# A 16-head attention layer in quads of four heads, with one transpose bank and projection pieces between transposes

### Which function is being tuned?

```python
q = hidden_state @ Wq + bq
k = encoder_hidden_state @ Wk + bk
v = encoder_hidden_state @ Wv + bv
scores = jnp.einsum('bkgld,bksd->bkgls', q, k) * scale + mask
attn = jax.nn.softmax(scores, axis=-1)
out = jnp.einsum('bkgls,bksd->bkgld', attn, v)        # 32 query heads of 16 features, 8 key heads
```

### What was edited?

The 16-head layer becomes a function of its own, `mha_attention`. Its scores take four heads at once, each on its own 32 rows, in banks 0 to 3; the queries are copied once by GpSimd and no longer masked. All transposes go through bank 4, and ScalarE and VectorE empty it in turn with one copy of 300 columns each. Key and value projections are cut into single contraction steps (`UNITS`) that stand ahead of each head's transposes. In the 32-head layer the key chunks, the value chunks and the copies around them come earlier by one quad. The core of the diff (`there(q, first)` is true for quads that exist):

```diff
-def attention(core, name, after):
+def mha_attention(core, name, after):
...
+    UNITS = [[("k", n // 4, n % 4) for n in (2 * slot, 2 * slot + 1)] for slot in range(8)]
+    UNITS += [[("v", n // 4, n % 4) for n in part_] for part_ in
+              ((0, 1), (2,), (3,), (4, 5), (6,), (7,), (8, 9), (10, 11))]
...
+        def scores(t, q, first):
+            u, c = q // 4, q % 4
...
+            pe.wait_ge(k_ready.sem, k_ready.at(t, 4 * u + c + 1))
+            if q or not first:
+                pe.wait_ge(scores_masked.sem, scores_masked.at(t, 4 * q))
+            for n in range(4):
+                a = slice(32 * n, 32 * n + 32)
+                pe.matmul(bank[n][0:L, 0:S], qs[u][a, c, :], kT[u][a, c, :], start=True, stop=True).then_inc(scores_ready.sem, 1)
...
+        def transposes(t, q, n, first):
+            h = 4 * q + n
+            pe.wait_ge(probs_ready.sem, probs_ready.at(t, h + 1))
+            if h or not first:
+                if n % 2 == 0:
+                    pe.wait_ge(copied_by_dve.sem, copied_by_dve.at(t, h // 2))
+                else:
+                    pe.wait_ge(copied_by_act.sem, copied_by_act.at(t, h // 2 + 1))
+            for j in range(3):
+                mm = pe.transpose(bank[4][:, j * L:(j + 1) * L], pr[h % 8][0:L, j * P:(j + 1) * P], ident[0:L, 0:L])
+            mm.then_inc(probs_transposed.sem, 1)
+        def step(t, q, first, last):                     # TensorE
+            u = q // 4
+            if q < QUADS:
+                scores(t, q, first)
+            if there(q - 2, first):
+                weighted(t, q - 2)
+            for n in range(4):
+                if q < QUADS and not (last and u):
+                    for what, c, k in UNITS[4 * (q % 4) + n]:
+                        (key_part if what == "k" else value_part)(t, u + 1, c, k)
+                if there(q - 1, first):
+                    transposes(t, q - 1, n, first)
...
+            if q < QUADS:                                # VectorE's step
...
+                for n in range(4):
+                    k = 4 * q + n
...
+                    dve.tensor_tensor_reduce(out=sm[n][0:L], in0=bank[n][0:L, 0:S], in1=nmask[u][0:L],
...
+                dve.wait_ge(exp_ready.sem, exp_ready.at(t, 4 * q + 4))
+                dve.reciprocal(rden[0:L, 4 * q:4 * q + 4], den[0:L, 4 * q:4 * q + 4]).then_inc(reciprocal_ready.sem, 1)
...
+                for n in range(4):
...
+                    dve.tensor_scalar(p, p, rden[0:L, h:h + 1], None, ALU.mult).then_inc(probs_ready.sem, 1)
+            if more and q % 4 == 3:
+                value_chunk(t, u + 1, 1)
+            copy(1)
...
+            if more and q % 4 == 2:
+                value_chunk(t, u + 1, 0)
+            copy(3)
+            if more and q % 4 == 3:
+                value_chunk(t, u + 1, 2)
...
+            if q < QUADS:                                # ScalarE's step
+                for n in range(4):
...
+                    act.activation(pr[k % 8][0:L, 0:S], sm[n][0:L], ACT.Exp, bias=nmx[0:L, k:k + 1],
+                                   scale=-1.0, accum_out=den[0:L, k:k + 1]).then_inc(exp_ready.sem, 1)
+            copy(0)
+            if q < QUADS and q % 4 < 2 and not (last and u):
+                keys(t, u + 1, 2 * (q % 4))
+            copy(2)
+            if q < QUADS and q % 4 < 2 and not (last and u):
+                keys(t, u + 1, 2 * (q % 4) + 1)
```

In `gqa_attention` (TensorE's step, then ScalarE's; VectorE's value copies and reciprocal move in the same way):

```diff
                 if q % 8 == 2:
-                    values(t, u, 0, first)
+                    values(t, u, 1, first)
                 if q % 8 == 3:
-                    values(t, u, 1, first)
-                if q % 8 == 4:
                     values(t, u, 2, first)
                 if not (last and u):
+                    if q % 8 == 4:
+                        keys(t, u + 1, (0,))
                     if q % 8 == 5:
-                        keys(t, u + 1, (0, 1))
+                        keys(t, u + 1, (1, 2))
                     if q % 8 == 6:
-                        keys(t, u + 1, (2,))
-                    if q % 8 == 7:
                         keys(t, u + 1, (3,))
             transposes((2, 3))
+            if q < QUADS and q % 8 == 1:
+                values(t, u, 0, first)
...
             exponential(0)
+            copy(0)
             exponential(1)
-            copy(0)
+            if q < QUADS and q % 8 == 7 and not (last and u):
+                keys(t, u + 1)
...
             copy(2)
-            if q < QUADS and q % 8 == 7 and not (last and u):
-                keys(t, u + 1)
```

More of the change, by code:

```diff
@@ L1399, in step @@
                 dve.reciprocal(rden[0:L, c:c + 32], den[0:L, c:c + 32]).then_inc(reciprocal_ready.sem, 1)
+            masked_scores(3)
+            copy(3)
+            if q < QUADS and q % 8 == 3:
+                values(t, u)
             if q % 8 == 4:
-                if q < QUADS:
-                    values(t, u)
                 if there(q - 12, first):
@@ L1566, in attention @@
     Wq = r.take(C, D)
[L1567 to L1582, removed]
+    Wk = r.take(C, D)
+    Wv = r.take(C, D)
+    Wo = r.take(C, D)
@@ L1583, in attention @@
+    vec = r.take(26, C)
+    w_end = r.at
+    qT = r.take(C, T)
+    told = norm_signals(core, name)
+    norms = [Norm(core, told, u, 0, 2 * u, 2 * u + 1).memory(r) for u in range(2)]
     over = r.at
     ctxt = [r.take(C, S) for _ in range(2)]
-    kT = [r.take(KC, S) for _ in range(2)]
-    raw = r.take(S) if gqa else None
+    kT = [r.take(C, S) for _ in range(2)]
     nmask = [r.take(S) for _ in range(2)]
-    qm = [r.take(NQ, C, L) for _ in range(2)]
-    vs = [r.take(3, NQ if gqa else 4, 32 if gqa else P) for _ in range(2)]
@@ L1590, in attention @@
-    pr = [r.take(S) for _ in range(8)]
-    pT = [r.take(3, 4, L) for _ in range(4)]
+    vs = [r.take(3, D) for _ in range(2)]
+    qs = [r.take(C, L) for _ in range(2)]
+    pr = [r.take(3 * P) for _ in range(8)]
+    pT = [r.take(3, 4, L) for _ in range(2)]
     nmx, den, rden, carry = (r.take(H) for _ in range(4))
[L1593 to L1607, removed]
+    masks = r.take(B * S // 4).bitcast(MASK)
+    r2 = Region(core.arena, over)
+    fc = r2.take(C, F)
+    pj = r2.take(F // P, D)
+    hid = [r2.take(F // P, N) for _ in range(2)]
+    left = start + 3 * C * D
+    behind = G // 2
+    yq = [v.rearrange("p a b -> p (a b)")[:, 0:C * N].rearrange("p (c n) -> p c n", c=C) for v in vs]
@@ L1637, in attention @@
-    weighted_sum, attention_ready = s("weighted_sum", SUMS), s("attention_ready", 2 if gqa else 8)
+    q_sum, q_ready, q_normed = s("q_sum", 2), s("q_ready", 8), s("q_normed", 8)
+    ctx_in, mask_in = [s(f"ctx{u}", 16) for u in range(2)], s("mask", 16)
+    mask_ready, q_copied = s("mask_ready", 2), s("q_copied", 2)
+    k_sum, v_sum, k_ready, v_ready = s("k_sum", 8), s("v_sum", 6), s("k_ready", 8), s("v_ready", 6)
+    zeroed = s("zeroed", 8)
+    scores_ready, scores_masked, exp_ready = s("scores", H), s("scores_masked", H), s("exp", H)
@@ L1648, in spans, with there @@
         return [(a + k * step, min(b, a + (k + 1) * step)) for k in range(n)]
[L1653 to L1659, removed]
[3 rows of a table removed]
-    TURNED = (2, 3, 4, 7) if gqa else (2, 3)
-    def there(h, first):
-        return h < H and (h >= 0 or not first)
     def turns(eng, step):
-        for k in range(H):
-            step(0, k, True, False)
+        for q in range(QUADS):
+            step(0, q, True, False)
         with eng.Fori(1, TURNS - 1) as t:
[L1676 to L1679, removed]
-    def sync(sp):
[L1683 to L1689, removed]
+            for q in range(QUADS):
+                step(t, q, False, False)
+        for q in range(QUADS + 2):
+            step(TURNS - 1, q, False, True)
+    def there(q, first):
+        return q < QUADS and (q >= 0 or not first)
+    def sync(sp):
+        core.load_weights(sp, after, spans(start, left, 2) + spans(left, w_end, 2),
+                          lambda a, b: dram[name + "_w"][:, a - start:b - start], lambda k: weights.sem)
+        every = dram["mask2"].rearrange("b s -> (b s)").unsqueeze(0).broadcast_to([L, B * S])
+        sp.dma_start(masks[0:L], every).then_inc(mask_in.sem, 16)
         def loads(t, b, u, first):
@@ L1707, in sync @@
                 loads(t, sp.snap(2 * t + u), u, False)
[L1708 to L1714, removed]
+        sp.wait_ge(attention_ready.sem, attention_ready.at(TURNS))
+        for v, n, done in ((fc, "L2_fc", fc_in), (pj, "L2_pj", proj_in)):
+            src = dram[n].rearrange("p (a b) -> p a b", b=v.shape[2])
+            q = v.shape[1] // 4
+            for j in range(4):
+                sp.dma_start(v[:, q * j:q * j + q], src[:, q * j:q * j + q]).then_inc(done.sem, 16)
     def tensor(pe):
-        if not gqa or after:
-            core.wait_before(pe, after)
+        core.wait_before(pe, after)
         pe.wait_ge(weights.sem, weights.at(1))
@@ L1740, in tensor @@
-        if gqa:
-            if not after:
-                pe.wait_ge(core.input_head.sem, core.input_head.at(1))
```

(175 more changed lines are left out.)

350 lines of the change are left out of this document (80 added, 270 removed), and 3 rows, old and new, of the table PROJECT.

### What does the profiler show before the change?

One profiled execution on the slowest core, in us unless ns is written; L12 is line 12 of the kernel. 1 busy time (PEld: TensorE's weight loads), 2 busy tenths in 40 slices (PEclk: granted clock), 3 DMA queues, 4 the chain that ended last, 5 costly groups with the idle time before them and its releaser, 6 DMA issues.

```text
span 3307.8 us, 54593 instructions
## 1 busy us (share of the span) xinstructions
PE 2962.5 (90%) x18304; PEld 2313.1 (70%) x18304; DVE 1982.4 (60%) x4864; ACT 1394.6 (42%) x3713; POOL 705.3 (21%) x484
## 2 busy tenths in 40 slices
PE   6888888868999999689999999999989789999986
PEld 6555555756888888586555555699989668888866
DVE  2777777338899999523454455500100588999993
ACT  0777777543343333253444444513221223333332
POOL 0010110014444444201000010000000244444440
PEclk9999999978999999799999999999999789999998
DMA  2100000213322223200000000300000333322230
GB/s 99 34 22 32 21 32 12 121 35 93 86 86 88 85 86 100 77 25 18 19 18 18 18 26 10 124 18 0 0 0 22 125 92 86 90 86 85 85 110 26
DMA packets 96306, 182.78 MB, mean 55 GB/s; under 512 B 10138, under 2 KB 87514, under 8 KB 92862
## 3 DMA queue, kind: packets, MB, share of 16 engines
q1 hardware_dynamic: 96190, 181.28, 17.6%
HBM read 171.34 MB, written 9.90 MB: 55 GB/s over the span
## 4 chain that ended last, share of the span: by engine, by line
PE 67%; issue 13%; DVE 13%; ACT 4%; POOL 1%; DMA 1%; DVEq 0%; SPq 0%; ACTq 0%; POOLq 0%
PE psum L467 17%; PE psum L272 11%; PE psum L1882 5%; PE psum L1765 5%; PE psum L1820 4%; PE psum L1783 4%; PE psum L1260 3%; DVE psum L666 3%; PE psum L458 2%; PE psum L474 2%; PE psum L1828 2%; DVE arena L689 2%; PE psum L248 2%; DVE arena L681 2%; PE psum L1272 2%
## 5 line engine op out<-in xcount | busy, mean ns | idle before, releaser
L467 PE MATMUL psum<-arena 128*128 128x200 f32 x4096 | 785.6, 351 | 84.9 <-DVE arena L845 33.3
L467 PEld LDWEIGHTS psum<-arena 128*128 128x128 f32 x4096 | 732.8, 200 | 173.3 <-issue 109.0
L1064 POOL TENSOR_TENSOR arena<-arena 128x800 f32<-128x800 f32 x256 | 455.6, 1780 | 512.3 <-DVE psum L666 512.2
L681 DVE TENSOR_TENSOR_SCAN arena<-arena,psum 128x808 f32<-128x808 f32 x256 | 470.1, 1836 | 59.6 <-PE psum L458 46.8
L272 PE MATMUL psum<-arena 128*128 128x200 f32 (+1 forms) x2048 | 351.6, 334 | 22.1 <-DMA arena<-L_w 20.3
L272 PEld LDWEIGHTS psum<-arena 128*128 128x128 f32 x2048 | 348.8, 191 | 23.1 <-DMA arena<-L_w 20.3
L1461 ACT ACTIVATE arena<-arena 100x361 f32<-100x361 f32 x512 | 299.9, 588 | 118.5 <-DVE arena L1372 113.2
L1046 POOL TENSOR_TENSOR arena<-arena 128x800 f32<-128x800 f32 x80 | 139.7, 1746 | 829.3 <-DVE arena L689 670.5
L2117 ACT ACTIVATE arena<-arena 100x361 f32<-100x361 f32 x256 | 153.1, 598 | 334.3 <-DVE arena L1978 332.3
L1372 DVE CUSTOM_DVE_ANT_0 arena<-psum,arena 100x361 f32<-100x361 f32 x512 | 254.2, 530 | 39.0 <-issue 34.6
L1978 DVE CUSTOM_DVE_ANT_0 arena<-psum,arena 100x361 f32<-100x361 f32 x256 | 135.6, 530 | 231.3 <-issue 231.2
(11 more groups left out here) (128 smaller groups left out, 4241.5 us busy)
## 6 DMA issues: line engine op xcount, KB each, us to landing
arena<-v_rows SPq DMA_DIRECT2D x512, 202.0 KB, 3.2
arena<-ctxT SPq DMA_DIRECT2D x32, 722.0 KB, 4.3
arena<-L_w SPq DMA_DIRECT2D x8, 1152.0 KB, 16.0
arena<-L_w SPq DMA_DIRECT2D x8, 1024.0 KB, 9.8
v_rows<-arena SPq DMA_DIRECT2D x32, 202.0 KB, 2.1
arena<-L_fc SPq DMA_DIRECT2D x4, 1024.0 KB, 7.9
arena<-L_pj SPq DMA_DIRECT2D x4, 1024.0 KB, 15.8
arena<-xT SPq DMA_DIRECT2D x4, 800.0 KB, 9.9
```

The costliest lines, as they stand in the source:

```text
L467: mm = pe.matmul(chunk(bank, j), m.W[n][:, k, c * P:(c + 1) * P], src[:, k, :], start=k == 0, stop=k == C - 1)
L681: dve.tensor_tensor_scan(m.ring[n % 4].rearrange("p j e -> p (j e)"), m.we[:, cc].rearrange("p j e -> p (j e)"), m.kv, 0.0, ALU.mult, ALU. ...
L1064: pool.tensor_tensor(sv, sv, rb, ALU.mult).then_inc(sem("r_states"), 1)
```

### How long did it take before?

| | |
|---|---|
| median of three runs | 3314.48 us |
| profiled execution, its own time | 3309.64 us |
| span of the profile | 3307.8 us, 54593 instructions |
| mean granted TensorE clock | 0.956 |
| TensorE matmul, weight load | 2962.5 us (90%), 2313.1 us (70%) |
| VectorE, ScalarE, GpSimd | 1982.4 us (60%), 1394.6 us (42%), 705.3 us (21%) |
| scores of the 32-head layer | 72.5 to 592 us |
| scores of the 16-head layer | 1524.4 to 2115.7 us |

### Did it help?

Change in run time: -3.0%.

The changed kernel takes 3215.34 us (median of four runs, 3212.33 to 3217.80) against 3315.01 us for the kernel before, measured beside it. The ratio is 0.9696, with a 95% interval of 0.9679 to 0.9713. The time is 99.7 us shorter; the prediction was 3260 us, with a range of 3205 to 3300. So the time lies inside the range, near its lower end, and the gain is nearly twice the one forecast.

What follows compares the result with a forecast made beforehand. The prediction took TensorE to bound the 16-head stage and ScalarE to pace the 32-head quads. It summed 3314 - 45 + 12 - 16, with some further gain, to 3260 us, range 3205 to 3300.

Steps and rivals of the forecast that it cites:

- The bound of the 16-head stage: 16-head stage: TensorE bounds it, busy for 585 of 596 us at the full clock.
- the relief: 16-head stage: four heads' scores together take 0.87 us, relieving TensorE of about 2 us in each quad.
- The chain through the single transpose bank: 16-head stage: transposes wait for copies of one bank; quads of 8.3 us with key pieces, 8.8 and 9.8 with values.
- the normalisation: 16-head stage, in the chain: four normalisations of 0.43 us each, ending with the reciprocal near 5.9 us.
- the last term, the value quads: 16-head stage: quads with value pieces take 8.8 and 9.8 us.
- the fifteen batches with projections: 16-head stage: 35 us a batch against 38, so fifteen batches give back 45 us.
- The last batch: 16-head stage: with no pieces to fill the chain, it loses some 12 us.
- The step that failed: 32-head stage: keys a quad ahead remove about 16 us of waits at batch boundaries.
- the wait of the boundary scores for the key copy: 32-head stage, batch boundary: scores wait 1.26 us in the case shown, 17 us in all.
- ScalarE paces the ordinary quads at 3.75 us: 32-head stage: ScalarE was taken to set the length of the quads, 3.75 us.
- the further gain that was allowed for: Some unsized gain where TensorE's queue runs ahead of the forecast chain, taking the sum to 3260 us.
- The way to the other side that was named: 16-head stage: one-bank chain costs 1 us more every quad, 64 us in all, giving 3325 us; chance of slower 0.08.

### Why was the prediction right in direction and range, and its gain too small by nearly half?

**The main cause.** The change takes two loads off two critical paths, and the gains add: with the new 16-head layer alone the kernel took 3261.9 us, with the 32-head part alone 3259.3, with both 3215.3, against 3307 to 3315 for the kernel before. In the 16-head stage the cause is that four heads' scores run at once on 32 rows each: with that alone undone (128 rows, one head after another) the kernel took 3273.4 us, 58 more, and the stage 623.4 us, as much as before the change. In the 32-head stage it is mainly the new order of ScalarE's copies, of which only one half was priced: its scores took 519.9 us before and 477.8 after, but 507.5 with the transpose copy alone put back behind the second exponential, and 539.9 with the key copy alone put back to the end of the quad. The value chunks and VectorE's order, which moved as well, were not undone apart.

**The bound of the 16-head stage was read rightly, the relief a little too large.** It was said that TensorE bounds this stage, and that four scores together relieve it by 2 us a quad. TensorE was busy for 585 of 596 us. The four scores measure 0.87 us together, and 2.59 us for the same eight matmuls on 128 rows, so the relief is 1.7 us: the 0.79 us a head behind the forecast are busy times that overlap, while in the kernel before it is 0.6 to 0.7 us from the start of a head's scores to TensorE's next work. The Trainium skill ("TensorEngine Tiling (Array Packing)", Theoretical Speedup) gives up to 4 times for a contraction of at most 32 rows; the trace here gives 3.0 times (2.59 over 0.87).

**The chain through the single transpose bank was right in its order and 0.2 to 0.7 us a quad too long.** Forecast were quads of 8.3, 8.3, 8.8 and 9.8 us; measured 8.11, 8.04, 8.53 and 9.12. One term that was mis-sized is the normalisation: four were taken as four times 0.43 us, while four in a row took 1.36 us in the timeline, 0.34 each. The quad's largest error is in the last term, the value quads. So the fifteen batches with projections gave 72 us (575.0 to 502.7) where 45 were forecast; the batch before was also 38.3 and not 38 us. Putting all pieces ahead of the first transposes shows that the pieces do fill the bank's round trips: the kernel then took 3343 us, 128 more, some 100 of them (an estimate from its quads at full clock) for the bare round trips. That a chain and not TensorE's load alone sets the quad is borne out too: 128-row scores add 1.72 us of work a quad and only 0.96 us of time.

**The last batch cost more than forecast, at a low clock.** A loss of 12 us was forecast for the batch that has no pieces. It lost 19.5 us (43.95 against 24.41). Its quads take 8.8 us, three transposes 0.73 us in place of 0.42, and the granted clock of the stretch is 0.59 of 2.4 GHz, so for most of it the 1.2 GHz level; TensorE had waited 2.62 us for a copy when the first long matmuls came. The prediction took all of the stage at the 2.4 GHz level that the kernel before showed. No run takes clock and chain apart, but with 128-row scores one quad of the last batch ran at the full clock and took 7.49 us, with more score work in it. By that an estimate for the clock's part is 1.3 us in a quad of 8.8, some 5 us over the four quads. The rest, not taken apart further, would be the chain without pieces and the tail behind the last scores.

**The step that failed is the 32-head stage: 16 us forecast, 42 measured.** The prediction saw the wait of the boundary scores for the key copy (1.26 us in the case shown, 17 us in all) and counted that alone; the 15 boundaries gave 21 us, and the other quads, which had no term, as much again. It said that ScalarE paces the ordinary quads at 3.75 us, which was wrong: ScalarE sat idle for 0.72 us in most of them, waiting for VectorE's next masked scores, and was busy for 78 of 100 us. What paced them was a loop over three engines: first exponential, second exponential, copy of the first transpose, transposes of the next heads, scores of the next quad, masked scores, and the next first exponential. In the timeline of the kernel before (the scores stand at 306.07 us):

```profile
303.78 0.60 ACT L1461 ACTIVATE arena<-arena 100x361 f32<-100x361 f32 x1 [1.59 <-DVE arena L1372]
...
304.38 0.58 ACT L1461 ACTIVATE arena<-arena 100x361 f32<-100x361 f32 x1
...
304.96 0.40 ACT L1473 ACTIVATE arena<-psum 128x300 f32<-128x300 f32 x1
...
305.41 0.73 PE L1260 MATMUL psum<-arena 100*128 100x100 f32 x6 [0.74 <-ACT arena L1473]
...
306.96 0.53 DVE L1372 CUSTOM_DVE_ANT_0 arena<-psum,arena 100x361 f32<-100x361 f32 x1
...
307.53 0.60 ACT L1461 ACTIVATE arena<-arena 100x361 f32<-100x361 f32 x1 [0.72 <-DVE arena L1372]
```

Each of these steps starts within 0.1 us of the end of the one ahead of it, so there is no slack on the way round, and the distances from start to start make the period: 0.60 + 0.58 + 0.45 + 0.66 + 0.89 + 0.57 = 3.75 us. The change puts the copy ahead of the second exponential, 0.5 us earlier, and six of the seven ordinary quads fall to 3.42 to 3.71 us; undoing that swap alone brings back 3.75 us and 29.7 us of the stage. The swap is in the diff, in two lines beside the key copy, and had no term in the sum. That the time still came out inside the range, 10 us above its lower end, is owed to the range's width on that side and not to this step: the further gain that was allowed for was TensorE's queue running ahead in the 16-head stage.

**The parts of the 32-head change need each other.** With the key copy alone put back to the end of ScalarE's order the stage took 539.9 us, 62 more than the change and 20 more than before it. The boundary quad grew to 5.16 us as a reading by waits would have it, but behind the wait, now 1.71 us, matmuls ran at nearly half speed and the granted clock over 100 us was 0.89. So all that the change does in this stage besides the swap is worth 12 us with the old order of the transpose copy (519.9 to 507.5 us), while the place of the key copy alone is worth 62 us with the new order, of which the longer boundaries make 22. The Trainium skill ("TensorE: Matmul & The Clock Gate", What's actually happening) says that the clock follows how busy TensorE has been; the trace agrees so far as the low clock stands behind waits, of 1.71 us here and of 2.62 us in the last batch of the 16-head stage.

**How the sum closes.** The terms forecast gave 3314 - 45 + 12 - 16 = 3265 us, taken as 3260. The measured ones differ by 27 us more from the batches, 26 us more from the 32-head stage and 7.5 us less from the last batch, which leads to 3219.5 us; 3215.3 were measured. The way to the other side that was named, a chain 1 us longer in every quad, is refuted by the quads of 8.0 to 9.1 us.

### What carries over to other kernels?

An engine that paces a stage is not idle in it: if the engine named as the pace shows an idle gap in every round, add up the loop through all engines that closes at that gap, and look which single instruction in it can be moved. Before counting the gain of work cut into pieces, ask what runs where the pieces end: the last round has none, and its waits can also cost TensorE its clock. When several small moves come in one diff, price each line that stands on the loop, not only the one that is named.

### What did the runs show of the hardware?

A wait of TensorE for the key copy, once per batch in the 32-head stage, was followed by a lower clock the more often the longer it was. With the key copy last again the waits were 1.6 to 1.7 us, and in 13 of 15 batches the granted clock of the 10 us from there on was 0.83 or lower. With the old layer they were 1.1 to 1.3 us: none of 15 was followed by a lower clock in the profile before, but two of 15 were when the new 16-head layer stood behind the old 32-head one (0.54 in the 10 us behind a wait of 1.26 us). What made the difference between these two profiles of the same code is not known. The price of the longer waits was 62 us in the stage, of which 15 boundaries longer by 1.46 us (5.16 against 3.70) explain 22; the other 40 stand in the quads behind, whose matmuls take nearly twice as long.

Where slower matmuls kept TensorE fully loaded, the clock stayed at 1.00: with 128-row scores it was busy for 540.50 of 540.50 us in the stretch viewed.
